# Two masked graph-attention layers on eight cores: order of the first adjacency, x and weight transfers

**Profile.** How to read it: one execution, slowest core, us unless ns; L and a number is a source line. 1 busy time by engine, 2 the same in 40 slices (tenths; PEclk the granted TensorE clock), 3 DMA queues, 4 the chain that set the end, 5 groups by cost and what they waited for, 6 DMA issues and landing times.

```text
span 857.4 us, 21809 instructions; the slowest of 8 cores (847.3 to 857.4 us)
## 1 busy us (share of the span) xinstructions
PE 727.6 (85%) x9383; PEld 697.2 (81%) x9383; DVE 629.7 (73%) x1097; ACT 661.5 (77%) x723; POOL 159.4 (19%) x215
## 2 busy tenths in 40 slices
PE   1378899987888889999888869999899978898993
PEld 0278799887877779999877869999898978898993
DVE  3599988657576576966676476886779457999977
ACT  2477699876767679888687777989798876999962
POOL 2575411002011020111210020110202002012011
PEclk9589999999999999999999999999999999999997
DMA  8999999999999999999999999999999999999600
GB/s 136 87 79 78 88 82 87 88 86 88 87 87 86 84 87 87 87 88 87 88 86 86 84 87 87 86 84 87 87 87 85 88 87 87 86 87 88 62 2 12
DMA packets 20543, 70.99 MB, mean 83 GB/s; under 512 B 3552, under 2 KB 3680, under 8 KB 20320
## 3 DMA queue, kind: packets, MB, share of 16 engines
q0 software_dynamic: 18432, 67.12, 93.2%
q1 hardware_dynamic: 1792, 2.43, 1.1%
q10 hardware_dynamic: 224, 0.07, 0.0%
HBM read 270.66 MB, written 0.26 MB: 316 GB/s over the span
## 4 chain that ended last, share of the span: by engine, by line
DMA 43%; PE 23%; DVE 20%; ACT 8%; issue 6%; SPq 1%; POOL 0%; DVEq 0%; POOLq 0%; ACTq 0%
DMA adj_sb<-adj_t 40%; PE acc L592 22%; ACT minus_sb L731 7%; DVE plus_sb L855 4%; DVE minus_sb L848 4%; DMA w_t_sb<-w_t 3%; DVE stage L913 1%; DVE sum_part L1141 1%; DVE stage L910 1%; DVE plus L1031 1%; DVE stage L896 1%; PE acc L636 1%; DVE stage L909 1%; DVE w_pair L1127 1%; DVE stage L870 0%
## 5 line engine op out<-in xcount | busy, mean ns | idle before, releaser
L731 ACT ACTIVATE minus_sb<-u_rows,uv 128x1024 int8<-128x1024 f32 (+1 forms) x576 | 563.1, 1047 | 97.3 <-PE acc L592 83.0
L592 PE MATMUL acc<-plus,plus_sb 128*128 128x195 bf16 x4480 | 437.4, 250 | 85.0 <-DVE plus_sb L855 82.3
L592 PEld LDWEIGHTS acc<-plus,plus_sb 128*128 128x128 fp8e4 x4480 | 383.5, 98 | 109.5 <-issue 103.8
L592 PE MATMUL acc<-minus,minus_sb 128*128 128x130 f16 x4544 | 315.3, 222 | 0.0
L592 PEld LDWEIGHTS acc<-minus,minus_sb 128*128 128x128 fp8e4 x4544 | 288.5, 99 | 0.6
L848 DVE TENSOR_TENSOR minus_sb<-minus_sb,adj_sb 128x1024 int16<-128x1024 int16 x224 | 162.8, 729 | 138.4 <-DMA adj_sb<-adj_t 126.7
L855 DVE TENSOR_TENSOR plus_sb<-adj_sb,minus_sb 128x1024 int16<-128x1024 int16 x224 | 158.3, 708 | 19.9 <-PE acc L592 19.5
L408 POOL DMA_DIRECT2D adj_sb<-adj_t x112 | 58.3, 523 | 587.7 <-DVE plus_sb L855 573.9
L731 ACT ACTIVATE minus_sb<-u_rows,other_uv 128x1024 int8<-128x1024 f32 x48 | 52.0, 1143 | 17.5 <-PE acc L592 15.0
L848 DVE TENSOR_TENSOR minus_sb<-minus_sb,own_adj 128x1024 int16<-128x1024 int16 x60 | 47.4, 796 | 4.5 <-ACT minus_sb L731 4.4
L855 DVE TENSOR_TENSOR plus_sb<-own_adj,minus_sb 128x1024 int16<-128x1024 int16 x56 | 39.7, 709 | 11.6 <-PE acc L592 11.6
(11 more groups left out here) (176 smaller groups left out, 399.1 us busy)
## 6 DMA issues: line engine op xcount, KB each, us to landing
adj_sb<-adj_t POOLq DMA_DIRECT2D x112, 512.0 KB, 28.7
own_adj<-adj_t POOLq DMA_DIRECT2D x16, 512.0 KB, 16.1
x_sb<-x_rows SPq DMA_DIRECT2D x1, 1024.0 KB, 16.8
x_sb<-x_rows SPq DMA_DIRECT2D x1, 768.0 KB, 10.1
x_sb<-x_rows SPq DMA_DIRECT2D x1, 256.0 KB, 4.9
out<-stage SPq DMA_DIRECT2D x1, 256.0 KB, 3.0
a_row<-a_row ACTq DMA_DIRECT2D x1, 64.0 KB, 5.3
w_ext<-w SPq DMA_DIRECT2D x2, 16.0 KB, 15.9
```

The source lines that it names most:

```text
L592: ins = nc.tensor.matmul(acc[:, bank + b // per_bank, place:place + cols], masks[:, j, column:column + P], parts[:, first + j, :, :].rearr ...
L731: ins = nc.scalar.activation(rows_view(t, minus_slot(t))[:, j, :], row, ACT.Sign, bias=v)
```

**Old kernel.**

- measured, median of 3: 857.55 us (856.65 to 858.24)
- span of the profiled execution (slowest core, core 4): 857.4 us
- spans of the eight cores: 847.3 to 857.4 us
- busy PE / DVE / ACT / POOL: 727.6 / 629.7 / 661.5 / 159.4 us
- adjacency transfers (queue q0): 67.12 MB, 93.2% of the span

**Reference program.**

```python
x = _layernorm(x + _L0_gnn_ref(x, adj, a0))        # slope 0.2, relu
x = _layernorm(x + _L1_gnn_ref(x, adj, W, a1))     # slope 0.01, elu

# layer 0                                # layer 1
wh1 = h @ a[:D, :]                       h = x @ W
wh2 = h @ a[D:, :]                       f1 = h @ a1;  f2 = h @ a2
e = wh1 + wh2.T                          e = leaky_relu(f1[:, None] + f2[None, :], 0.01)
e = where(e > 0, e, 0.2 * e)             e = where(adj > 0, e, MASK)
scores = where(adj > 0, e, MASK)         attention = softmax(e, axis=1)
attention = softmax(scores, axis=1)      h_prime = attention @ h
h_prime = attention @ h                  return elu(h_prime)
return relu(h_prime)
```

**Change tried.** GpSimd issues loads 0 and 1 before it waits for x, load 2 where load 1 was, and loads 6 to 17 one to two places sooner in its program. x comes in two transfers instead of three. The four transfers of w and its transpose go to ScalarE's queue. TensorE's product with the transpose of w moves from the front of its program to step 1 of pass 0; the norm's steps on VectorE move from step 8 to 11, the copies that make `w_pair` from step 1 to 29, the two sums over the nodes from steps 5 and 16 to 18 and 21.

```diff
-X_PARTS = ((0, GB), (GB, BLOCKS // 2), (BLOCKS // 2, BLOCKS))
+X_PARTS = ((0, GB), (GB, BLOCKS))
@@
-WEIGHTS, NORM, KEEP_NORM, BOUND = 1, 4, 8, 15
+PROJECT_W, WEIGHTS, NORM, KEEP_NORM, W_PAIR, BOUND = 1, 4, 8, 11, 29, 15
@@
-NODE_U, NODE_SUM, SUM_NODES = (9, 12), (5, 16), 27
+NODE_U, NODE_SUM, SUM_NODES = (9, 12), (18, 21), 27
@@ gpsimd
+            load(0)
+            load(1)
             pool.wait_ge(x_loaded[0], 16)
-            load(0)
             pool.wait_ge(a_loaded, 16)
             multiply_u(0, GB)
-            load(1)
+            load(2)
 
             pool.wait_ge(x_loaded[-1], 16)
-            load(2)
             pool.tensor_tensor(product_v[:, V_POOL:BLOCKS, :], x_sb[:, V_POOL:BLOCKS, :],
...
             load(4)
             load(5)
+            load(6)
...
-            loads_after = {1: (6,), 2: (7,), 3: (8, 9), 4: (10, 11), 5: (12, 13), 6: (14,),
-                           7: range(15, GROUPS * BATCHES)}
+            loads_after = {1: (7, 8), 2: (9, 10), 3: (11, 12), 4: (13, 14), 5: (15, 16), 6: (17,),
+                           7: range(18, GROUPS * BATCHES)}
@@ sync
-            for half in range(2):
-                rows = slice(half * F, (half + 1) * F)
-                sp.dma_start(w_ext[rows, 0:F], w).then_inc(consts_loaded, 16)
-                sp.dma_start(w_t_sb[:, half, :], w_t).then_inc(consts_loaded, 16)
@@ tensor
-            pe.wait_ge(consts_loaded, CONSTS)
-            nc.tensor.matmul(acc[:, OTHER, 0:2], w_t_sb[:, :, :].rearrange("k r m -> k (r m)"), a1_sb[:, :],
-                             start=True, stop=True).then_inc(w_projected, 1)
...
+                if n == 0 and s == PROJECT_W:
+
+                    pe.wait_ge(consts_loaded, CONSTS)
+                    nc.tensor.matmul(acc[:, OTHER, 0:2], w_t_sb[:, :, :].rearrange("k r m -> k (r m)"), a1_sb[:, :],
+                                     start=True, stop=True).then_inc(w_projected, 1)
@@ scalar
+            for half in range(2):
+                rows = slice(half * F, (half + 1) * F)
+                act.dma_start(w_t_sb[:, half, :], w_t).then_inc(consts_loaded, 16)
+                act.dma_start(w_ext[rows, 0:F], w).then_inc(consts_loaded, 16)
@@ vector
                         nc.vector.tensor_copy(w_wide[:, :], w_ext[0:F, F + 1:FP].to_broadcast([F, P])).then_inc(w_ready, 2)
+                    if s == W_PAIR:
+
+                        dve.wait_ge(w_ready, 2)
                         dve.wait_ge(ones_made, 2)
                         for half in range(2):
```

**Effect.** About level: a run takes 0.4% less time than it did.

The changed kernel takes 853.84 us (851.46 to 857.23), the kernel before on the same chip 857.37 us (854.39 to 859.79): a ratio of 0.996, 95% interval 0.9949 to 0.9971, which is 3.4 us less by the ratio (2.5 to 4.4) and 3.5 us by the medians. The spans of the eight cores in the profiled execution are 845.7 to 853.1 us (before: 847.3 to 857.4); their mean falls by 2.4 us, from 851.9 to 849.5. The profiled execution itself took 854.90 us.

The account below looks back on a forecast made before the run. The prediction took the adjacency transfers to bound the kernel; 2 us from the start and 3 us from the hole at 60 to 80 us sum to 5 us less, giving 852.5 us, range 849.5 to 856.2 us.

Parts of the forecast that it names:

- The adjacency stream bounds the kernel: Whole kernel: adjacency transfers keep the DMA engines busy from 80 us on, at 86 GB/s, and the end follows the stream.
- The 22 us: Adjacency loads: some 22 us of slack between the masks that free a slot and the transfer that needs it.
- The hole between 60 and 80 us: Adjacency stream at 73 GB/s, as loads 8 and 9 are issued only at 63.07 us; sooner loads gain 3 us.
- The start: First 20 us, share 0.80, 4 us idle: issuing loads 0 and 1 at about 1.5 us gains 2 us back.
- The x transfers landing 2 to 3 us later: Kernel start: x shares the DMA engines with the loads from the start, so it lands 2 to 3 us later.
- One long v part: VectorE before pass 0: one long v part costs about 3 us more.
- Pass 0 beginning some 4 us sooner: Start of pass 0: some 4 us sooner, with the wait for the transpose of w gone.
- a sooner pass 0 has no value of its own: Pass 0: its sooner start is given no value of its own, with 22 us of slack behind it.
- The sum: Adjacency stream: 2 us at the start and 3 us from 60 to 80 us make 5 us off the end.
- The rival of the prediction: Start: x crowded out, pass 0 10 us later, VectorE's later work spends the slack; about 860 us; chance of slower 0.07.
- the later work of VectorE: Pass 0: moved sums and copies given no value; in the rival they delay pass 0 further until the slack is spent.

**Why the prediction was right, and where one term was wrong.**

The main cause of the 3.4 us: between 60 and 80 us the DMA engines of the slowest core were busy for a share of 0.87 only and moved 73 GB/s, because GpSimd, which issues the adjacency loads between its own work, came to loads 8 and 9 only at 63.07 us. Load 7, the last in the queue, was by then nearly through: the engines were busy for shares of 0.57, 0.44 and 0.61 in the three stretches of 2 us from 60 us on, which is 2.8 us idle, load 7 landed at 64.2 us, and the first packet of load 8 moved at 65.2 us, 2.2 us after its issue. The changed kernel has them in the queue well ahead (load 8 issued at 36.48 us on its slowest core), the share is 1.01, and the stream runs without a break. With nothing changed but the order of those loads the kernel took 0.9958 of the time before (3.6 us less), with pass 0 starting no sooner (38.9 us in the mean of the cores, 37.8 before).

The adjacency stream bounds the kernel, and the end follows it: right. In the changed kernel with loads 8 to 17 issued late (load 8 at 63.8 us) the loads from number 40 on landed 6.2 to 6.8 us later than with nothing changed but the order of the loads, and the time was 6.5 us longer, 1.0036 of before, though pass 0 began 5.3 us sooner. The 22 us that the prediction found between the masks that free a slot and the transfer that needs it are slack of the compute, not of the stream.

The hole between 60 and 80 us, put at 3 us: right. It was worked out as the missing rate of one stretch, (86 - 73) / 86 x 20 us, on the slowest core, and closing it measured 3.6 us (2.6 to 4.6). That the size came out so close is in part luck. The same sum gives 0 for core 2 of the kernel before (86 GB/s), 3.3 us for core 1 (72 GB/s) and 4.9 us for core 6 (65 GB/s), and the mean over the cores of load 15's landing fell by 2.3 us only. The time counts the slowest core, and that core was the worst off: its load 15 landed at 116.9 us, the mean was 113.6.

The start, put at 2 us for loads 0 and 1 issued at once: wrong, no gain from it shows. This is the term that makes 5 us out of 3.4. With the start alone changed (loads 0 and 1 at once, x in two transfers) the kernel took 1.0013 of the time (0.9999 to 1.0028), and loads 0 to 5 landed within 0.1 us of where they land with the old start. I took a low average share over the first 20 us for idle time that sooner loads could fill. The stretches of the kernel before show where the idle time lay (core 4, the last two columns are DMA share and GB/s):

```profile
0.00:2.00 2.00, 0.00 (x0) 0.00 (x0) 1.00 (x4) 0.25 (x1) 0.70 (x6) 1.00 0.04 7
2.00:4.00 2.00, 0.00 (x0) 0.00 (x0) 0.34 (x3) 1.24 (x2) 0.00 (x0) 1.00 0.47 118
4.00:6.00 2.00, 0.00 (x0) 0.00 (x0) 0.00 (x0) 0.00 (x0) 0.06 (x1) 1.00 0.60 186
6.00:8.00 2.00, 0.00 (x0) 0.00 (x0) 1.42 (x3) 0.00 (x0) 1.98 (x3) 1.00 0.97 224
8.00:10.00 2.00, 0.00 (x0) 0.00 (x0) 0.65 (x1) 1.25 (x5) 0.42 (x1) 1.00 0.99 206
```

Nearly all the idle time lies before 6 us; from then on x fills the engines. And no load issued at 1.71 us moved before 7.0 us. The packets of the changed kernel's slowest core in its first 7 and in its first 8 us, by queue (packets, MB, share of the stretch; q1 is x, q10 the small transfers, q0 the loads; the first view has no line for q0):

```profile
DMA packets 338, 1.04 MB, mean 149 GB/s; under 512 B 32, under 2 KB 160, under 8 KB 288
q1 hardware_dynamic: 194, 0.98, 50.3%
q10 hardware_dynamic: 144, 0.07, 11.9%
...
q0 software_dynamic: 2, 0.01, 1.9%
```

By 8 us two packets of load 0 had moved. So the first packets of the early loads came after the hole that they were to fill; what the loads took from then on they took from x, whose last part reached VectorE at 16.4 us in the mean of the cores, 14.8 us before. The Trainium skill ("DMA: Bandwidth & Descriptors", section "SWDGE vs HWDGE vs iDMA") says that the two kinds of queue feed different queues inside each DMA engine and that the engine takes turns between them; the trace agrees in that both queues move side by side: in the first 16 us of the changed kernel x's queue holds 44.6% and the loads' queue 34.1% of the engines' time. The same page's section "Specifications" gives about 1 us to the first byte for transfers issued by GpSimd; here it is 5.4 to 6.3 us for load 0 of the changed kernel, issued at 1.71 us, and 1.8 to 4.8 us for load 0 of the kernel before, issued at 5.2 to 8.1 us, and the measurement decides.

The x transfers landing 2 to 3 us later: the direction was right, the size 1.6 us. One long v part costing VectorE some 3 us more: right, as VectorE was through with v 4.5 us later (25.2 us against 20.7 in the mean of the cores), of which 1.6 us are x. Pass 0 beginning some 4 us sooner: 3.5 us (34.3 us against 37.8 in the mean of the cores), as the wait for the transpose of w is gone.

That a sooner pass 0 has no value of its own: right, as the kernel with loads 8 to 17 late shows, but the step missed what hangs on it. GpSimd's program waits for VectorE's splits in pass 0, so its issues move with pass 0. With nothing changed but w (its transfers on ScalarE's queue, its product in step 1 of pass 0, the moved steps of VectorE) and every load at its old place, pass 0 began at 30.2 us, loads 8 and 9 were issued at 53.5 us in the mean and not at 59.1, the hole closed by itself, and the time was 0.9953 of before, 4.0 us less. The sum did not suffer, as it is one hole and two ways to close it; a forecast for either part alone that left out this link would have.

The rival of the prediction, x crowded out so far that pass 0 begins 10 us later, did not happen, and the later work of VectorE costs nothing that the runs show: the kernel with w alone changed has it too. Not settled: whether the new start costs time. Alone it is 0.13% slower, with an interval that reaches 0. It does delay pass 0: by 1.0 us where w is waited for (39.8 us against 38.9 with the old start, same chip), and by 3.4 us where it is not (33.5 us with the new start and the w change, 30.2 us with the w change alone, same chip), and GpSimd's later issues move with it. The changed kernel without the new start was not run.

**What to carry to other kernels.**

Where a stream of transfers bounds a kernel, look for stretches in which its rate is under the steady rate, and ask what each late issue waited for; such a hole is worth its missing bytes, once, and several changes that close it do not add up. An issue placed in the program of an engine that also computes moves with whatever starts that engine's work, so a wait at the very front (here a 16 KB transfer of weights that landed 26 us after its issue) can open a hole 30 us later. Where a row of one core is compared with a row of another, look at the mean of all cores too. An idle share at the start is worth nothing to a transfer whose first packet comes only after the idle time has ended.

**What the runs showed of the hardware that I had not expected.**

The first load's first packet hardly followed its issue: issued at 1.71 us it came 5.3 to 7.4 us after the issue (24 cores of three kernels), issued at 5.1 to 8.2 us it came 1.8 to 4.8 us after (24 cores of the three others), and in no run before 7.0 us. A load issued later into an empty queue was quicker: load 8 of the kernel with loads 8 to 17 late took 1.2 to 2.6 us to its first packet. So issuing loads 0 and 1 some 3 to 8 us sooner moved no landing of loads 0 to 7 by more than 0.4 us. What holds the first load back is open.

The copies that make `w_pair`, two of 64 x 66 elements, took 4.52 us together before (slowest core), while GpSimd multiplied. The change moves them to step 29, and the next instruction of VectorE in that place takes the wait over. The changed kernel, slowest core:

```profile
38.68 4.55 DVE L864 CAST minus<-stage 128x520 f16<-128x520 f32 x1
38.77 1.03 POOL L330 TENSOR_TENSOR stage<-x_sb,fac 128x512 f32<-128x512 f32 x1
...
51.38 0.42 DVE L864 CAST minus<-stage 128x520 f16<-128x520 f32 x1
```

The same cast takes 0.42 us at 51.38 us and 4.55 us at 38.68 us, where GpSimd runs four instructions in a row up to 42.9 us. GpSimd is busy at 51.38 us too, but there it is the one that seems to wait: its copy of 128 x 8 elements, begun at 48.92 us, takes 2.93 us, against 0.23 to 0.68 us for the two at 36.99 and 38.14 us, and ends with the cast. The Trainium skill ("SBUF — State Buffer", section "SBUF: two separate sides") has VectorE and GpSimd share one pair of ports under an exclusive lock, held for a whole instruction; the cast that ends 0.3 us after GpSimd's row of instructions agrees with it, though it waits for several of them and not for one, and no run here takes GpSimd's work away to show the cause. No cost of it shows at the end: the kernel with w alone changed has the same cast at 4.55 to 4.57 us and took 0.9953 of the time before.
